# Value projection turned around: x held stationary, the value weights moving, in place of projection, copy and transposes

**Trace summary.** How to read it: one execution, slowest core, us unless ns; L and a number is a source line. 1 busy time by engine, 2 the same in 40 slices (tenths; PEclk the granted TensorE clock), 3 DMA queues, 4 the chain that set the end, 5 groups by cost and what they waited for, 6 DMA issues and landing times.

```text
span 1826.5 us, 29974 instructions
## 1 busy us (share of the span) xinstructions
PE 1788.1 (98%) x8389; PEld 1470.1 (80%) x8389; DVE 1429.4 (78%) x2675; ACT 1249.4 (68%) x2425; POOL 1364.3 (75%) x1071
## 2 busy tenths in 40 slices
PE   7889999999999999999999999999999999999997
PEld 5767888888888888888888888888888888888885
DVE  5676888778777878787788887877787787778787
ACT  4565776677676767676676667767766776767665
POOL 3246878788787878777788878778787887878785
PEclk9999999999999999999999999999999999999999
DMA  7233222122222213132444322222221222222133
GB/s 263 93 104 87 69 77 84 56 84 76 81 80 60 89 49 106 52 92 69 144 156 136 102 64 82 82 75 71 72 87 51 87 73 86 75 63 86 52 104 121
DMA packets 88767, 161.68 MB, mean 89 GB/s; under 512 B 9616, under 2 KB 10976, under 8 KB 88704
## 3 DMA queue, kind: packets, MB, share of 16 engines
q1 hardware_dynamic: 87984, 159.16, 28.2%
q0 software_dynamic: 720, 1.77, 0.4%
HBM read 147.78 MB, written 13.11 MB: 88 GB/s over the span
## 4 chain that ended last, share of the span: by engine, by line
PE 91%; DVE 3%; ACT 2%; issue 1%; DMA 1%; POOL 1%; SPq 0%; DVEq 0%; ACTq 0%
PE pO L540 20%; PE pG L540 19%; PE pQ L540 19%; PE pY L540 10%; PE pK L540 10%; PE pS L540 5%; PE pC L540 4%; PE pZ L540 3%; PE pK L612 1%; PE pK L599 1%; DMA raw<-wstream 1%; ACT yw L866 0%; DVE small L1409 0%; ACT sg L866 0%; DVE wl L1187 0%
## 5 line engine op out<-in xcount | busy, mean ns | idle before, releaser
L540 PE MATMUL pO<-wh,yq 128*128 128x512 f32 (+1 forms) x1021 | 343.2, 397 | 0.9 <-issue 0.9
L1199 DVE SCALAR_TENSOR_TENSOR pS<-pS,scal,gb 128x128 f32<-128x128 f32 x512 | 145.0, 352 | 184.7 <-PE pS L540 140.8
L1612 POOL TENSOR_TENSOR yw<-yw,s 128x512 f32<-128x512 f32 x128 | 165.6, 1294 | 165.0 <-ACT yw L866 164.5
L1627 POOL TENSOR_TENSOR wl<-raw,wh 128x512 fp32r<-128x512 f32 x214 | 286.0, 1357 | 1.8 <-ACT wh L866 1.8
L1617 POOL TENSOR_TENSOR yq<-yw,yq 128x512 fp32r<-128x512 f32 x127 | 194.2, 1529 | 102.5 <-ACT yq L866 99.2
L540 PEld LDWEIGHTS pO<-wh,yq 128*128 128x128 f32 (+1 forms) x1021 | 192.4, 188 | 47.4 <-issue 2.1
L540 PE MATMUL pG<-xh,wh 128*128 128x512 f32 (+1 forms) x516 | 212.9, 413 | 0.0
L1598 POOL TENSOR_TENSOR q<-tq,tr 128x512 f32<-128x512 f32 x128 | 173.0, 1351 | 50.6 <-DVE tr L1241 50.6
L540 PE MATMUL pG<-xh,wl 128*128 128x512 f32 (+1 forms) x516 | 203.1, 394 | 0.0
L540 PE MATMUL pQ<-xh,wh 128*128 128x512 f32 (+1 forms) x516 | 201.7, 391 | 0.0
L1608 POOL TENSOR_TENSOR qe<-q,gb 128x512 f32<-128x512 f32 x128 | 198.2, 1548 | 4.6
(11 more groups left out here) (272 smaller groups left out, 4624.2 us busy)
## 6 DMA issues: line engine op xcount, KB each, us to landing
raw<-wstream SPq DMA_DIRECT2D x224, 256.0 KB, 5.2
gb<-decay_rows SPq DMA_DIRECT2D x128, 256.0 KB, 3.8
gb<-decay_exps SPq DMA_DIRECT2D x128, 256.0 KB, 4.8
acc<-x SPq DMA_DIRECT2D x16, 256.0 KB, 8.6
fg<-gate_layer SPq DMA_DIRECT2D x12, 256.0 KB, 5.2
fx<-x SPq DMA_DIRECT2D x12, 256.0 KB, 6.1
out<-fg SPq DMA_DIRECT2D x12, 256.0 KB, 2.0
x_hi<-xh SPq DMA_DIRECT2D x2, 1024.0 KB, 5.9
```

The source lines that it names most:

```text
L540: return nc.tensor.matmul(o, l, r, start=start, stop=stop)
L1199: last = stt(out=pS[:, c], in0=pS[:, c], scalar=scal_v[:, DT, s, h:h + 1], in1=dec[:, c], op0=ALU.mult, op1=ALU.mult)
L1612: tt(heads(yw[:, :]), heads(yw[:, :]), chunk_of(s_v, s), ALU.mult).then_inc(g_t, 1)
L1627: tt(slab(wl, k), part(raw, slot), slab(wh, k).bitcast(F32), ALU.subtract).then_inc(w_lo_done, 1)
```

**Old kernel.**

| | before |
|---|---|
| median of 3 runs | 1829.33 us (1828.5 to 1829.54) |
| the profiled execution, its time / its span | 1828.79 us / 1826.5 us |
| TensorE (PE) busy | 1788.1 us, 98%, 8389 instructions |
| weight loads (PEld) | 1470.1 us, 80% |
| VectorE (DVE) / ScalarE (ACT) / GpSimd (POOL) busy | 78% / 68% / 75% |
| DMA, mean | 89 GB/s |
| granted TensorE clock | 0.995 of full speed |

**Task.**

```python
xn = _layernorm(x)
q = (xn @ Wq.T).reshape(B, L, 32, 128); k = (xn @ Wk.T).reshape(B, L, 8, 128)
v = (xn @ Wv.T).reshape(B, L, 8, 128)                 # the projection that is changed
q, k = rope(q), rope(k); k, v = repeat(k, 4), repeat(v, 4)
dt = softplus(xn @ Win.T + dt_bias); G = cumsum(dt * A) # inside each chunk
xc = v * dt
y_intra = (q k^T * decay) @ xc
state   = state * exp(G_last) + (k * exp(G_last - G))^T @ xc   # chunk by chunk
y_inter = (q * exp(G)) @ state_before
y = rms_norm(y_intra + y_inter) * gnorm_w * silu(xn @ Wg.T)
out = x + (y @ Wo.T) * silu(ffn(xn))                  # ffn: 512 x 512 plus LoRA
```

**Modification.** TensorE takes 128 tokens of x as the stationary side and the four 128x128 blocks of the value weights as the moving side. For each of the unit's 4 chunks it does 4 x 3 fp32r matmuls of 128x128 into that chunk's quarter of pK, which then holds tokens by channels at once. The copy to SBUF by ScalarE, the four transposes, and their two semaphores are gone. The bank's users wait for the projection instead of the transposes, and the next keys' rotation waits for GpSimd's last read of vT (its scratch tile, which it now has alone).

```diff
--- before.py
+++ after.py
@@ -241,13 +241,13 @@
         gl_out = [sem(f"gl_out{i}") for i in range(2)]
         out_out = [sem(f"out_out{i}") for i in range(6)]
 
-        pe_names = ("scores", "qproj", "oproj", "y", "kproj", "vproj", "cstate", "sumsq", "ktrans", "vtrans",
+        pe_names = ("scores", "qproj", "oproj", "y", "kproj", "vproj", "cstate", "sumsq", "ktrans",
                     "gproj", "oproj_half")
-        (pe_s, pe_q, pe_o, pe_y, pe_kp, pe_vp, pe_cs, pe_ss, pe_kt, pe_vt, pe_g, pe_oh) = pe_sems = [
+        (pe_s, pe_q, pe_o, pe_y, pe_kp, pe_vp, pe_cs, pe_ss, pe_kt, pe_g, pe_oh) = pe_sems = [
             sem("pe_" + n) for n in pe_names]
-        act_names = ("w_hi", "decay", "ysq", "ysq_hi", "vT", "v32", "kn", "ln_ss", "rms", "y_hi",
+        act_names = ("w_hi", "decay", "ysq", "ysq_hi", "v32", "kn", "ln_ss", "rms", "y_hi",
                      "exp_gate", "ln_gate", "sigm", "vs_hi", "s_hi", "q_hi", "kT_hi", "v_copy")
-        (a_wh, a_dec, a_y2, a_y2h, a_vT, a_v, a_kn, a_ln, a_r, a_yh, a_e, a_u, a_sg, a_vsh, a_dh, a_qh, a_kTh, a_vc) = act_sems = [
+        (a_wh, a_dec, a_y2, a_y2h, a_v, a_kn, a_ln, a_r, a_yh, a_e, a_u, a_sg, a_vsh, a_dh, a_qh, a_kTh, a_vc) = act_sems = [
             sem("act_" + n) for n in act_names]
         dve_names = ("scal", "negg", "s_decayed", "weighted", "rope", "w_lo", "acc", "krope", "state",
                      "ysq_lo", "ygated", "gclamp", "vs_lo", "kn_lo", "s_lo", "v_lo", "q_lo", "kT_lo")
@@ -603,14 +603,13 @@
                 if n is not None:
                     pe.wait_ge(w_lo_done, after(n))
                 pe.wait_ge(a_kn, after(u)); pe.wait_ge(v_knl, after(u))
-                project(pK, VALUES, usb, pe_vp)
-
-            def values_transpose(u):
-                pe.wait_ge(a_vT, after(u))
                 for i in range(CU):
-                    cols = slice(i * C, (i + 1) * C)
-                    last = nc.tensor.transpose(pK[:, cols], vT[:, cols], ident)
-                last.then_inc(pe_vt, 1)
+                    tok = slice(usb * UNIT + i * C, usb * UNIT + (i + 1) * C)
+                    for kt in range(KT):
+                        cols = slice(VALUES * 512 + kt * P, VALUES * 512 + (kt + 1) * P)
+                        last = mm3(pK[:, i * C:(i + 1) * C], xh_v[:, kt, tok], xl_v[:, kt, tok],
+                                   wh[:, cols], wl[:, cols], kt == 0, kt == KT - 1)
+                last.then_inc(pe_vp, 1)
 
             def attention(t, s, k, u, pY, free):
                 pe.wait_ge(a_dh, after(t)); pe.wait_ge(v_dl, after(t))
@@ -703,8 +702,6 @@
                         gates_end(h, usb)
                     if not late:
                         output(t - 1, N if s == 1 else None)
-                    if ahead and h == 3:
-                        values_transpose(un)
                     if late:
                         keys(un, usb, weights(KEYS))
                     if s < KEPT:
@@ -847,7 +844,6 @@
             gates(1, 1, 0, KERN + nth(3))
             values(0, 0, KERN + nth(VALUES))
             first_head(2)
-            values_transpose(0)
             first_head(3)
             for j in range(BATCH):
                 steps(j, 0, j == 0, False, False)
@@ -909,12 +905,8 @@
 
                 f(sh[:, :], pY[:, :], ACT.Square).then_inc(a_y2h, 1)
 
-            def values_t(u):
+            def values_hi(u, t):
                 act.wait_ge(pe_vp, after(u))
-                f(vT[:, :], pK[:, :], ACT.Copy).then_inc(a_vT, 1)
-
-            def values_hi(u, t):
-                act.wait_ge(pe_vt, after(u))
                 act.wait_ge(pe_y, after(t))
                 f(vh[0][:, :], pK[:, :], ACT.Copy).then_inc(a_v, 1)
 
@@ -994,8 +986,6 @@
                         continue
                     if not (first and s == 0):
                         rms(t - 1)
-                    if ahead and h == 3:
-                        values_t(un)
                     later = s % CU == 0 and not (first and s == 0)
                     if later:
                         values_hi(U + s // CU, t - 1)
@@ -1157,10 +1147,9 @@
             gate_sigmoid(0)
             keys(0, 0, -1)
             gate_sigmoid(1)
-            values_t(0)
             act.wait_ge(v_neg, after(0))
             gate_sigmoid(2)
-            values_copy(0, -1, pe_vt)
+            values_copy(0, -1, pe_vp)
             values_hi(0, -1)
             decay(0, 0)
             keys_hi(0, -1)
@@ -1250,7 +1239,7 @@
 
             def key_rope(u, usb):
                 dve.wait_ge(pe_kp, after(u))
-                dve.wait_ge(pe_vt, after(u - 1))
+                dve.wait_ge(g_k, after(u - 1))
                 dve.wait_ge(pe_kt, after(u - 1)); dve.wait_ge(v_kTl, after(u - 1))
                 tok = slice(usb * UNIT, (usb + 1) * UNIT)
                 tt(kr[:, :], pK[:, :], cosT[:, tok], ALU.mult)
```

**Effect.** Change in run time: +4.2%.

| | before | after |
|---|---|---|
| median of 5 runs | 1829.54 us (1828.5 to 1830.67) | 1906.29 us (1905.3 to 1907.27) |
| ratio to before, 95% interval | | 1.0417 [1.0407, 1.0428] |
| span of the profiled execution | 1826.5 us | 1903.0 us |
| PE busy | 1788.1 us | 1861.9 us |

What follows compares the result with a forecast made beforehand. TensorE was taken to bound the kernel: per 512-token unit, 5.3 us added against 3.20 us removed makes 2.1 us longer; 32 units make 68 us, 1829 + 68, about 1896 us, range 1874 to 1920.

Steps and rivals of the forecast that it cites:

- The price of a narrow matmul: Value projection on TensorE: each of 48 fp32r matmuls costs 0.11 us, a 128x128 weight load not covered; 5.3 us a unit.
- The way to a faster kernel: Value projection: loads hidden, 0.057 us each, projection stays 2.75 us, only transposes go, 1815 us; chance of faster 0.03.
- The price of a float32 matmul: Value projection: a narrow fp32r matmul costs two records, 0.22 us; unit 7.4 us longer, about 2065 us; one chance in seven.
- The removal of the transposes: Four transposes a unit leave TensorE: 0.45 us, 0.11 each, going into the time nearly whole.
- A few us may come back where TensorE waits less: TensorE's waits for the other engines: a few us may be gained; no exact size given.
- The copy taken from ScalarE: The removed copy on ScalarE, which has slack: gives nothing.

**Why the prediction was right, and where a step of it missed.**

**The main cause.** The changed kernel took 1906.29 us beside 1829.54 us because TensorE, which sets the time, needs longer for the value projection: 48 matmuls with 128 moving columns cost 5.36 us a unit of 512 tokens, where 12 matmuls with 512 columns cost 2.75 us. Each of the 48 has a weight load of its own, and loading 128 stationary columns takes 0.11 us, while 128 moving columns pass in 0.06 us. With the narrow matmuls in place and the copy and the transposes kept, the kernel took 1915.60 us (1912.8 to 1919.2): 32 units times 2.61 us are 84 us; the measured rise is 86. Leaving out the transposes gave back only a part of that.

**The price of a narrow matmul: right, and now shown.** The forecast put it at 0.11 us, since transposes cost as much, and so does each of the two records of a float32 matmul of that width (the product of queries and state is done in float32), and took it for a weight load that the moving columns don't cover. With 64 columns stationary and the same 128 moving, the spacing fell to 0.06 us and the kernel to 1829.13 us. With 64 columns moving and the whole stationary side it stayed at 0.11 us at full clock. In the changed kernel's own trace the first narrow matmul of a unit's 48, whose load was hidden behind a wide one, is followed after 0.06 us. The Trainium skill, "TensorE: Matmul & The Clock Gate", section "LDWEIGHTS (loading the stationary operand)", gives a load as its columns divided by 1.2, in ns: an estimate by it is 107 ns for 128 columns and 53 ns for 64. The trace agrees for 128 (111 to 112 ns). For 64 it shows a spacing of 60 ns, which the 128 moving columns alone would take, so no run here measures that load.

**The rivals fell.** The way to a faster kernel, narrow matmuls at a quarter of a wide one's price (0.057 us, 1815 us), would have needed hidden loads; only the first of the 48 was hidden. The price of a float32 matmul, 0.22 us and 2065 us, did not come either.

**The removal of the transposes: mis-sized.** The forecast took what leaves TensorE to go into the time nearly whole: 0.45 us in each of 32 units, 14 us. With the copy and the transposes left out and the projection unchanged the kernel gained only 7 us (1823.18 beside 1829.9 us). The units come in groups of two. In the first of a group the removal paid in full; behind the second, 0.33 us of it came back as a wait of TensorE. The PSUM bank of the attention's output (pY) may be overwritten only when VectorE has gated it, and the way there, from the gate's clamp through ScalarE's sigmoid, root mean square and high part of the values and VectorE's low parts, takes 6.4 us in both kernels. Before, it left TensorE's weight load for pY a slack of some 0.03 us; after, the load starts 0.42 us late in the first step of each group. With one of the three sigmoid operations left out in the step before, the wait was gone, and a group took 109.20 us in place of 109.52.

**"A few us may come back where TensorE waits less": wrong in sign.** The forecast allowed some gain from fewer waits, and the change made a new one: about 0.33 us a group, 5 us over 16 groups.

**The sum.** The forecast was 1829 + 68, about 1896 us (its 2.1 us a unit times 32 is 67). The block costs 5.36 and not the rounded 5.3 us, so 32 x 2.16 = 69 us; the wait adds 5; together 74 of the 77 us. Of the rest, about 1.3 us appear in the last group, where the clock is at 1.2 GHz for 3.4 us behind a wait of TensorE of 3.25 us, at a place where the kernel before had full clock. The other 1 to 2 us were not traced. The measured time is inside the forecast range of 1874 to 1920 us and 10 us above the forecast, and half of these 10 is the wait, which the forecast did not have.

**The copy taken from ScalarE** gave nothing that can be seen: ScalarE's busy time fell from 1249.4 to 1225.8 us, and of the 4.69 us that a group gained, 4.32 are TensorE's own work and about 0.33 the wait. No run left out the copy alone, so this is read from the sum and not shown.

**What to carry to other kernels.**

- Before a projection is turned to save a transpose, count stationary loads: here a 128-column load costs 0.11 us, by estimate as much as 250 moving columns (512 cost 0.229), and the turned form needs 48 loads for what 12 did. The 48 uncovered loads cost 5.36 us; 12 wide matmuls, whose loads are covered, and four transposes cost 2.75 + 0.45 = 3.20 us.
- Two of each three narrow matmuls (high by high and high by low part) have the same stationary side, and the trace shows a load for each all the same. Whether the second load can be spared was not tried.
- Work taken off the bounding engine pays only until the next dependency. Look at the slack of the wait behind each place where the work stands, and measure it at the turn of the weight load, which stands one matmul ahead of the turn of its own: it was 0.03 us here, where the matmul's turn would suggest 0.37, and the removal was 0.45 us. At the other of the two places it paid in full.

**What the runs showed of the hardware that had not been expected.**

With only 64 columns moving per load of 128, TensorE's records stayed gapless, yet the granted clock fell to 1.2 GHz inside or just behind every unit's block of 48 narrow matmuls, and the kernel took 1997.18 us at a mean clock of 0.945. The blocks with 128 moving columns, with the whole stationary side or half of it, left the clock at 2.4 GHz (mean 0.995 in both kernels). TensorE was busy for 98% of the span in all three, so the busy share did not tell of it; the rows of the clock have to be read beside it. The Trainium skill, "TensorE: Matmul & The Clock Gate", section "What's actually happening", says that the clock is gated by how busy the engine has lately been and has two levels, 1.2 and 2.4 GHz. Both levels are in this trace; a stretch that the profile counts as wholly busy was still followed by the low one. What in those matmuls decides it was not tried.
